# Score banks cut by query chunk and key tile, in an attention tower on one core

**Trace summary.** The page is one execution under the profiler, slowest core; times in us unless marked ns, Lnnn a source line. Parts: engine busy times, 40 slices in busy tenths (PEclk is TensorE's granted clock), DMA queues, the critical chain, the costliest instruction groups (busy, mean ns, idle before and its releaser), DMA issues.

```text
span 5127.0 us, 120060 instructions
## 1 busy us (share of the span) xinstructions
PE 4726.6 (92%) x42756; PEld 2314.2 (45%) x42756; DVE 1301.7 (25%) x2985; ACT 4596.1 (90%) x5018; POOL 42.8 (1%) x76
## 2 busy tenths in 40 slices
PE   3699999999999999999999999999999999999994
PEld 2344444444444444444444444444444444444442
DVE  6114002332114321142212421223211332001125
ACT  0699999999899998999999999999989999899991
POOL 0000000000000000000000000000000000000000
PEclk7899999999999999999999999999999999999996
DMA  3423323334332423333333342433432342332312
GB/s 104 93 51 74 68 40 73 60 94 63 61 62 66 110 40 68 61 82 82 53 66 62 74 93 38 88 59 86 72 53 60 62 111 41 61 60 43 59 29 65
DMA packets 132339, 344.89 MB, mean 67 GB/s; under 512 B 21709, under 2 KB 89752, under 8 KB 118424
## 3 DMA queue, kind: packets, MB, share of 16 engines
q1 hardware_dynamic: 131760, 336.83, 33.6%
HBM read 218.87 MB, written 117.87 MB: 66 GB/s over the span
## 4 chain that ended last, share of the span: by engine, by line
PE 66%; ACT 21%; issue 7%; DVE 3%; DMA 1%; ACTq 1%; SPq 1%; DVEq 0%
PE PO L980 31%; PE S L957 27%; ACT E L545 21%; PE PO L878 2%; PE PO L916 1%; PE PO L871 1%; PE PO L866 1%; PE PO L895 1%; PE PO L869 1%; PE PO L902 1%; DVE DX L719 0%; ACTq L543 0%; DMA QA<-shift_scratch 0%; ACTq L538 0%; DVE XN L613 0%
## 5 line engine op out<-in xcount | busy, mean ns | idle before, releaser
L545 ACT ACTIVATE E<-S 128x1008 f32<-128x1008 f32 x4992 | 4589.9, 1046 | 418.2 <-PE S L957 363.7
L980 PE MATMUL PO<-E,VX 128*32 128x393 f32 (+4 forms) x27136 | 2509.4, 486 | 28.0 <-issue 24.3
L957 PE MATMUL S<-QA,KA 50*128 50x504 f32 (+28 forms) x13120 | 1995.0, 389 | 223.8 <-ACT E L545 96.2
L957 PEld LDWEIGHTS S<-QA,KA 50*128 50x128 f32 x13120 | 1229.4, 185 | 1158.8 <-ACT E L545 822.0
L980 PEld LDWEIGHTS PO<-E,VX 128*32 128x32 f32 x27136 | 767.5, 109 | 1096.4 <-issue 510.8
L781 DVE COPY OB<-PO 128x393 f32<-128x393 f32 x128 | 72.8, 569 | 1344.6 <-PE PO L980 1344.6
L878 PE MATMUL PO<-XNT,WQK 128*128 128x224 f32 x448 | 149.4, 424 | 38.6 <-DVE QB L669 38.0
L669 DVE TENSOR_SCALAR QB<-PO,BQK 128x448 f32<-128x448 f32 (+1 forms) x112 | 76.6, 684 | 356.1 <-PE PO L878 346.0
L719 DVE RECIPROCAL DX<-DX 128x3138 f32<-128x3138 f32 x8 | 158.1, 19765 | 15.8 <-DMA DX<-o_scratch 15.8
L878 PEld LDWEIGHTS PO<-XNT,WQK 128*128 128x128 f32 x448 | 72.9, 200 | 144.9 <-issue 96.7
L630 DVE COPY H<-PO 128x512 f32<-128x512 f32 (+1 forms) x56 | 35.5, 633 | 337.8 <-PE PO L866 337.3
(11 more groups left out here) (80 smaller groups left out, 1135.5 us busy)
## 6 DMA issues: line engine op xcount, KB each, us to landing
QA<-qk_scratch SPq DMA_DIRECT2D x384, 196.1 KB
KA<-qk_scratch SPq DMA_DIRECT2D x384, 196.1 KB
o_scratch<-OB SPq DMA_DIRECT2D x128, 196.5 KB, 1.9
qk_scratch<-PARTS SPq DMA_DIRECT2D x64, 392.5 KB, 3.5
qk_scratch<-PARTS SPq DMA_DIRECT2D x64, 392.0 KB, 4.0
v_scratch<-VRES SPq DMA_DIRECT2D x32, 400.0 KB, 3.1
VH<-v_scratch SPq DMA_DIRECT2D x64, 200.0 KB, 4.1
DX<-o_scratch SPq DMA_DIRECT2D x48, 196.5 KB
```

Of the source, the lines that this page charges most:

```text
L545: nc.scalar.activation(E[:, at:at + UW].rearrange("p (n w) -> p n w", w=BW), S[u % SLOTS][:, :, 0:BW], ACT.Exp, scale=SCALE).then_inc(prob ...
L957: last = nc.tensor.matmul(S[u % SLOTS][0:r, n, at:at + w], KA[par][rows_, kt * P:kt * P + r].bitcast(F32R), QA[par][rows_, q0:q0 + w].bitc ...
L980: last = nc.tensor.matmul(PO[half][32 * j:32 * j + 32, to:to + c1 - c0], VX[par][0:r, kt, :], E[0:r, c0 % EW:c0 % EW + c1 - c0], start=kt ...
```

**Starting point.**

| | before |
|---|---|
| median of three runs | 5126.05 us (5125.8 to 5131.55) |
| profiled execution, its own time | 5128.83 us |
| span of its trace | 5127.0 us |
| ScalarE busy | 4596.1 us (90%) |
| TensorE busy | 4726.6 us (92%) |
| VectorE busy | 1301.7 us (25%) |
| chain of waits: TensorE, ScalarE | 66%, 21% |
| DMA queue q1 | 336.83 MB, 33.6% of 16 engines |

**Task.**

```
h = concat(cls_tok, cls, patches @ W.T + b)             # (8, 3138, 128)
q, k, v = heads(layernorm(h) @ Wqkv.T + bqkv)           # (8, 8, 3138, 16) each
q, k = rope(q), rope(k)
attn = softmax(q @ k.T / 4)                             # 3138 x 3138 a head
h = h + (attn @ v) @ Wproj.T + bproj
s = softmax(mean(layernorm(h), 1) @ Wg + bg)            # one of 16 experts an image
h = h + max(s) * (layernorm(h) @ We[argmax] + be[argmax])
```

**Change tried.** A bank now holds exactly one query chunk (448 columns, the last 450) against one key tile; the first half of the queries is chunks 0 to 3, the second chunks 4 to 6. That makes 175 banks a head, paired into 85 units of two banks and 5 of one (the last two of the first half, the last three of the second): 90 units. Strips are 1,792 and 1,350 columns. In the second half a bank is 450 wide for each chunk. The two halves of a background piece stand two groups apart (for the image before: one group, as it was), at other groups. The query and key parts are stored as their chunks become ready, and a head's queries are loaded before its keys; for the first head, before the key parts are stored.

```diff
-HALF = 1570
-BW = 504
-UW = 2 * BW
-UPH = -(-STRIPS * HALF // UW)
+HALVES = [range(0, 4), range(4, NC)]
+WIDTH = [CW, CMAX]
+SPLIT = CW * 4
+BANKS = [(k, c) for k in range(STRIPS) for c in HALVES[k // NT]]
+def units_of(first, last):
+    alone = next(n for n in range(1, 7) if (last - first - n) % 2 == 0 and ((last - first - n) // 2 + n) % 3 == 0)
+    return ([[x, x + 1] for x in range(first, last - alone, 2)] + [[x] for x in range(last - alone, last)])
+MIDDLE = 4 * NT
+UNITS = units_of(0, MIDDLE) + units_of(MIDDLE, len(BANKS))
+UPH = len(UNITS)
...
-JW = 393
-OLOADS = 8
+JW = [CW, 338]
+SPAN = [CW * 4, CMAX * 3]
+O_PIECES = list(output_pieces())
+OLOADS = len(O_PIECES)
...
-SLOT_GROUPS = (1, 3, 5, 7, 9, 14, 16, 18, 20, 22)
-A_AT = {h: dict(zip(SLOT_GROUPS[:NG], range(NG * h, NG * h + NG))) for h in range(5)}
-C_AT = {5: dict(zip(SLOT_GROUPS[4:], range(0, 6))),
-        6: dict(zip(SLOT_GROUPS[:1] + SLOT_GROUPS[3:], range(6, 2 * NG))),
-        7: dict(zip(SLOT_GROUPS[:1] + SLOT_GROUPS[2:], range(2 * NG, NCP)))}
+A_GROUPS = (1, 5, 9, 13, 18, 22, 26)
+C_GROUPS = (1, 5, 8, 11, 14, 18, 21, 24, 27)
+A_GAP, C_GAP = 2, 1
+A_AT = {h: dict(zip(A_GROUPS, range(NG * h, NG * h + NG))) for h in range(5)}
+C_AT = {5: dict(zip((11, 14) + C_GROUPS[5:], range(0, 6))),
+        6: dict(zip(C_GROUPS, range(6, 2 * NG))),
+        7: dict(zip(C_GROUPS, range(2 * NG, NCP)))}
...
             def store_parts(a, side, g=None, u=0):
-                wait_apart(sp, parts_ready, 2 * a + side + 1, passed)
-                for p in range(PARTS_):
-                    for i, (x, y) in enumerate(QSPAN):
-                        paced(g, u + PACE * (4 * p + i))
+                for i, (c0, c1) in enumerate(QSPAN):
+                    wait_apart(sp, parts_ready, 2 * NC * a + NC * side + c1, passed)
+                    x, y = CHUNKS[c0][0], CHUNKS[c1 - 1][0] + CHUNKS[c1 - 1][1]
+                    for p in range(PARTS_):
+                        paced(g, u + PACE * (2 * i + p))
                         sp.dma_start(qk_s[a, side, p, :, x:y], PARTS[:, p, x:y]).then_inc(qk_stored, 16)
...
             store_parts(0, 0)
+            sp.wait_ge(qk_stored, 128)
+            sp.wait_ge(v_stored, 64)
+            sp.wait_ge(rows_set, 2)
+            load_queries(0, 0, 0)
             store_parts(0, 1)
...
-            load_head(0, 0, 0)
+            load_keys(0, 0, 0)
...
-                at = u % RING * UW
-                nc.scalar.activation(E[:, at:at + UW].rearrange("p (n w) -> p n w", w=BW),
-                                     S[u % SLOTS][:, :, 0:BW], ACT.Exp, scale=SCALE).then_inc(probs, 1)
+                n, w, at = len(UNITS[u]), WIDTH[half_of(u)], E_AT[UNITS[u][0]]
+                nc.scalar.activation(E[:, at:at + n * w].rearrange("p (n w) -> p n w", w=w),
+                                     S[u % SLOTS][:, 0:n, 0:w], ACT.Exp, scale=SCALE).then_inc(probs, 1)
...
-                left, right = ([(n, *piece) for piece in pieces(2 * u + n)] for n in range(2))
-                for n, k, q, at, w in filter(None, chain.from_iterable(zip_longest(left, right))):
-                    kt, rows_, q0 = k % NT, slice(TILE * n, TILE * n + KS), k // NT * HALF + q
+                for n, x in enumerate(UNITS[u]):
+                    k, c = BANKS[x]
+                    kt, rows_, w = k % NT, slice(TILE * n, TILE * n + KS), WIDTH[k // NT]
                     r = rows_of(kt)
-                    last = nc.tensor.matmul(S[u % SLOTS][0:r, n, at:at + w],
-                                            KA[par][rows_, kt * P:kt * P + r].bitcast(F32R),
-                                            QA[par][rows_, q0:q0 + w].bitcast(F32R), start=True, stop=True)
+                    last = nc.tensor.matmul(S[u % SLOTS][0:r, n, 0:w], KA[par][rows_, kt * P:kt * P + r].bitcast(F32R),
+                                            QA[par][rows_, CW * c:CW * c + w].bitcast(F32R), start=True, stop=True)
...
                 for j in range(4):
-                    x, y = k * HALF + JW * j, k * HALF + JW * j + J_WIDTHS[j]
-                    cut = -(-x // EW) * EW
-                    spans = [(x, cut), (cut, y)] if x < cut < y else [(x, y)]
-                    for c0, c1 in spans:
-
-                        to = c0 - k * HALF - JW * j
-                        last = nc.tensor.matmul(PO[half][32 * j:32 * j + 32, to:to + c1 - c0], VX[par][0:r, kt, :],
-                                                E[0:r, c0 % EW:c0 % EW + c1 - c0], start=kt == 0 and c0 == x,
-                                                stop=kt == NT - 1, skip_group_check=True)
+                    x = E_AT[FIRST_BANK[k] + j] if half == 0 else E_AT[FIRST_BANK[k]] + JW[1] * j
+                    w = min(JW[half], SPAN[half] - JW[half] * j)
+                    last = nc.tensor.matmul(PO[half][32 * j:32 * j + 32, 0:w], VX[par][0:r, kt, :], E[0:r, x:x + w],
+                                            start=kt == 0, stop=kt == NT - 1, skip_group_check=True)
...
-                        for first in (i, i - 1):
-                            half = i - first
-                            bank = bank_of(first)
+                        for half in range(2):
+                            first = i - A_GAP * half
                             if first in a_at:
+                                bank = bank_of(first)
...
+                            first = i - C_GAP * half
                             if first in c_at:
+                                bank = bank_of(first)
```

More of the change, by code:

```diff
@@ L1 @@
 from contextlib import ExitStack
-from itertools import chain, zip_longest
 import concourse.bass as bass
@@ L40 @@
 CMAX = CHUNKS[-1][1]
-HALF = 1570
+HALVES = [range(0, 4), range(4, NC)]
 STRIPS = 2 * NT
-BW = 504
-UW = 2 * BW
-UPH = -(-STRIPS * HALF // UW)
+WIDTH = [CW, CMAX]
[7 more added lines that the diff above has]
+UPH = len(UNITS)
+UNIT_OF = {x: u for u, unit in enumerate(UNITS) for x in unit}
 SLOTS = 3
 RING = 6
+UW = 2 * CMAX
 EW = RING * UW
@@ L57, with half_of, query_of, output_pieces @@
 UPI = UPH * HEADS
-JW = 393
-J_WIDTHS = [JW, JW, JW, HALF - 3 * JW]
-OW = 2 * JW
-OLOADS = 8
[L62 to L76, removed]
+assert UPH % RING == 0
+def half_of(u):
+    return BANKS[UNITS[u][0]][0] // NT
+TAIL = len(BANKS) - len(HALVES[1])
+E_AT = {x: (UNIT_OF[TAIL] % RING * UW + CMAX * (x - TAIL) if x >= TAIL else
+            UNIT_OF[x] % RING * UW + WIDTH[half_of(UNIT_OF[x])] * UNITS[UNIT_OF[x]].index(x)) for x in range(len(BANKS))}
+FIRST_BANK = [BANKS.index((k, HALVES[k // NT][0])) for k in range(STRIPS)]
+LAST_UNIT = [UNIT_OF[FIRST_BANK[k] + len(HALVES[k // NT]) - 1] for k in range(STRIPS)]
+JW = [CW, 338]
+SPAN = [CW * 4, CMAX * 3]
+assert all(E_AT[FIRST_BANK[k] + i] == E_AT[FIRST_BANK[k]] + CMAX * i for k in range(NT, STRIPS) for i in range(3))
+OW = sum(JW)
+def query_of(half, position):
+    if half == 0:
+        return position
+    c, off = position // CMAX, position % CMAX
+    return SPLIT + CW * c + off if off < CHUNKS[4 + c][1] else None
+def output_pieces():
+    for half in range(2):
+        for j in range(4):
+            run = None
+            for col in range(min(JW[half], SPAN[half] - JW[half] * j)):
+                q = query_of(half, JW[half] * j + col)
+                if run and (q is None or q != run[3] + run[4]):
+                    yield tuple(run)
+                    run = None
+                if q is not None:
+                    run = run or [half, j, col, q, 0]
+                    run[4] += 1
+            yield tuple(run)
+O_PIECES = list(output_pieces())
+OLOADS = len(O_PIECES)
+assert sorted(q for _, _, _, q0, w in O_PIECES for q in range(q0, q0 + w)) == list(range(N))
+def strips_done(units):
+    return sum(u < units for u in LAST_UNIT)
+def strips_begun(units):
+    return max([0] + [BANKS[x][0] + 1 for unit in UNITS[:units] for x in unit])
+GROUP_STRIPS = [range(strips_done(SLOTS * i + 1) if i else 0, strips_done(SLOTS * (i + 1) + 1)) for i in range(GPH)]
 SECOND = next(i for i in range(GPH) if NT in GROUP_STRIPS[i])
@@ L122 @@
 TILE = 64
-NQ = 2 * HALF
 NSH = NT * P
@@ L129 @@
 NQT = len(QUARTERS)
-QSPAN = [(x, y) for x, y in ((0, 785), (785, 1570), (1570, 2354), (2354, N))]
+QSPAN = [(0, 2), (2, 4), (4, 6), (6, NC)]
 MLOADS = 2 * 3
@@ L237, in vit_tower @@
         KA = [sb(f"KA{i}", [P, N]) for i in range(2)]
-        QA = [sb(f"QA{i}", [P, NQ]) for i in range(2)]
+        QA = [sb(f"QA{i}", [P, N]) for i in range(2)]
         VH = [sb(f"VH{i}", [P, NT, HD]) for i in range(2)]
@@ L241, in vit_tower @@
         E = sb("E", [P, EW])
-        OB = sb("OB", [P, JW])
+        OB = sb("OB", [P, max(JW)])
         S = [ctx.enter_context(nc.psum_tensor(f"S{i}", [P, 2, 512], F32)) for i in range(SLOTS)]
@@ L377, in find_maxima, with load_queries, load_keys @@
                 wait_apart(sp, m_stored, 32 * HEADS * a + 32 * HEADS + 32, passed)
-            def load_head(a, head, par, g=None):
+            def load_queries(a, head, par, g=None):
```

(61 more changed lines are left out.)

**Forecast.** The prediction took ScalarE's exponentials to bound the loop. It summed 5126 + 54 (instructions) - 150 (waiting) - 14 (earlier start) + 2 (end loads) to about 5018 us, 8 times in 10 between 4965 and 5090.

**Outcome.** The kernel now needs 5.8% more time.

| | before | after |
|---|---|---|
| median | 5127.29 us (4 runs) | 5425.06 us (5412.19 to 5433.81, 4 runs) |
| ratio, 95% interval | | 1.0578 (1.0566 to 1.0591) |
| profiled execution, its own time | 5128.83 us | 5421.8 us |
| span of its trace | 5127.0 us | 5419.8 us |

The account below looks back on a forecast made before the run.

Parts of the forecast that it names:

- ScalarE bounds the loop, and 12 more instructions a head cost 54 us: ScalarE's exponentials: 768 more instructions, each with about 0.07 us fixed cost, add about 54 us; columns hardly change.
- 150 of the 264 us of waiting vanish: ScalarE's idle time in the loop, some 264 us waiting for TensorE's score matmuls: about 150 us was expected to go.
- a free group follow to catch up: TensorE's groups of six: 2.3 to 2.7 us against ScalarE's 2.45 us, then a group without a piece makes up lateness.
- pieces beside two wide strips: TensorE groups with a background piece and two strips: waiting there was counted among what stays, without its own size.
- Short units at the head's end cost half a microsecond to one: Where three short units end a head, half a microsecond to one of ScalarE waiting a head stays.
- Earlier queries gain 14 us ahead of the loop; more loads cost 2 us behind it: First unit, at 168 us before, starts earlier: a guessed 14 us saved; more loads of sums at the end cost perhaps 2.
- The way to the other side: Pieces still land on full groups, no waiting goes, extra instructions cost 54 us: about 5180 us; chance of slower 0.09.

**Why the prediction was wrong.**

The kernel became 298 us slower because TensorE now delivers scores late more often: ScalarE's idle time inside the loop rose by 247 us, and its busy time by 68 us. A first unit that came earlier gave 25 us back. Three causes of the idle time were each shown by taking them away: moving the reciprocal gave 87 us, moving one strip at a head's end 52 us, spreading the wide strips 46 us, and all three together 174 us.

Part of the idle time came while TensorE's clock was low. Inside the loop TensorE ran at the lower of its two levels (granted clock 0.50, 1.2 GHz) for 284 us instead of 122 us, and 89 of the 247 us of further idle time lie there. At one such place two wide strips took 2.79 instead of 1.71 us. With all three edits together it was 127 us at the lower level, though none of them aims at the clock. So the lower clock came and went with the waits; which of the two brought the other about, and how much the clock alone cost, was not tested.

With all three the kernel was still 125 us slower than the one before: 86 us more busy time of ScalarE and 39 us more idle time. This remainder was not isolated. The busy time is not the price of the instructions alone, since an exponential that starts late while the one before it still runs leaves no gap. Most units without a gap follow at 0.89 us in the kernel before, and at 0.80 us after (short ones at 0.42 us). By these medians, as an estimate, 78 units take 69.4 us and 90 units 70.1 us, so the instructions cost about 40 us in 64 heads. What the loop takes beyond that is lateness, seen or hidden: about 410 us before, 685 us after and 520 us with all three edits. By this estimate the remainder is some 110 us of lateness and 40 us of instructions, less the 25 us at the start. The gaps that grew against the kernel before are those ahead of the heads' first units (48 instead of 16 us) and in the second half of the queries (97 instead of 55 us), where three of seven pieces now stand instead of two.

**ScalarE bounds the loop, and 12 more instructions a head cost 54 us.** The mechanism was right. The exponentials' busy time rose by 68 us, but about 40 us of it are the instructions, by the estimate above: the forecast took 0.07 us for the fixed part from a cadence of 0.91 us, which held late starts already, and 0.89 us leaves about 0.05 us. The Trainium skill ("ScalarE: Activation LUTs", section "What ACT_TABLE_LOAD costs") gives 186 ns and 0.833 ns a column for an instruction with immediate scale and bias, and 93 ns of overlap with the next. By that, as an estimate, each further instruction costs 186 less 93 ns, and 768 of them 71 us; the spacing measured here gives about 40 us, and the measurement decides.

**150 of the 264 us of waiting vanish.** This step failed. It compared a group's sum on TensorE (2.3 to 2.7 us) with a group's sum on ScalarE (2.45 us) and let "a free group follow to catch up". Instead of falling by 150 us, the idle time in the loop rose by 247 us. No more can be saved up than three score units, and what counts is the longest stretch of TensorE between one score unit and the next. The new strips lie unevenly, one and two of 1,792 columns in turn, and the group of two stands in no sum of the forecast, which names it only among what stays ("pieces beside two wide strips"). The 2.56 us of such a group from the last score unit to the next exponential outlast the buffered units, so even heads without pieces lost 0.18 us every six units, while the kernel before ran such heads without a gap. With the two strips put between the score units those gaps no longer showed and the lateness behind them was halved, from 0.34 to 0.16 us; the gain was 46 us in all, since TensorE, where pieces are due, then had no idle time left.

The Trainium skill ("Perfetto Trace Analysis", section "Optimization Strategy") says that the same gap repeating on the engine that should be full can mean too few buffers for the next tile. The 0.18 us gap repeats in this way; with the strips spread and the buffers unchanged it no longer showed in heads without pieces, so here the order of the work was about half of it.

**Short units at the head's end cost half a microsecond to one.** The mechanism was right and seen ahead (0.86 us in a head without pieces, 1.26 us in the mean over all heads), but it was counted as waiting that stays. It was new waiting: ahead of the heads' first units ScalarE's gaps rose from 16 to 80 us.

**What the prediction did not look at** was VectorE, idle three quarters of the time. In the kernel before its reciprocal of 19.77 us ended 1.59 us before the copy of a head's sums was due. The new places of the pieces put the last piece at the head's end, and the reciprocal, which follows it in VectorE's order, went past the copy. TensorE may not write the freed bank before that copy, and waited 83.6 us for it in six images. This was the largest of the three losses that were undone: moved to another head, the same reciprocal cost 87 us less.

**Earlier queries gain 14 us ahead of the loop; more loads cost 2 us behind it.** The first unit started at 142.39 instead of 168.25 us, 26 us earlier, of which 25 us are less idle time. From the last copy of sums to the end the trace went from 102.8 to 105.6 us, near the forecast.

**The way to the other side** was named as pieces landing on full groups, at 5180 us. It went that way, but 245 us further, since that bound let the waiting stay as it was and did not let it grow.

**What to carry to other kernels.**

Where one engine feeds another through a few buffers, compare the longest stretch between two deliveries with what the buffers hold, not the sums per group; an uneven order costs time although both averages fit. When places in an order are moved, follow each long instruction that stands behind them in a queue, also on an engine that is mostly idle: how near it stood to what waits for it is seen as the idle time just after it (1.59 us here). Cutting work into cleaner pieces has a price that can be had from rows ahead of time, here 768 instructions at about 0.05 us (an estimate); take it from the spacing of units that follow without delay, not from the busy time, which hides late starts.

**What the runs showed that was not expected.**

Splitting a run of like matmuls cost TensorE time: two wide strips back to back took 1.64 us (631.70 to 633.34 in the kernel after), but a strip between score units took 0.89 us to the next instruction's start (386.48 to 387.37 with the strips spread), and a score unit alone 0.39 to 0.40 us, where three in a row took 0.80 to 0.82 us. Spreading the strips freed ScalarE only where TensorE had that time to spare.
